# Starting a router's front inside the stage before it, in a six-stage mixture-of-experts kernel

## The diff under test

`EARLY = 3` groups of stage 3's front move into stage 2, whose object gets stage 3 as its `heir`. VectorE takes the statistics of groups 0 and 1 in pair 2 and those of group 2 in pair 3. GpSimd normalises the three groups and makes their lower parts; TensorE turns them into bank 7 at steps 1, 3 and 5 of pair 3 and makes the logits of the 12 tiles at step 7; ScalarE copies at steps 2, 4 and 6. ScalarE rounds the shared weights in pair 2, and GpSimd subtracts them. In stage 3 group 3 alone is left in the front; units 0 and 1 stand ahead of its turn on TensorE. There are now 12 shared units in the lead of stage 5 and 13 in that of stage 3 (`LATE = 1`), four and three behind. Steps of units stand at four places in the sort, and the moves begin one unit later (two in stage 3). Stage 5's front keeps its place.

```diff
-LEAD = 11
+EARLY = 3
+LATE = 1
@@ class Front
+    def early_rows(self, pool, g):
+        self.spread.gpsimd(pool, range(g, g + 1))
+        self.spread.wait(pool, g)
+        for q in range(GROUP):
+            ins = normalise(self.net.nc.gpsimd, self.net, self.rows(g)[:, q, :], g * GROUP + q)
+        ins.then_inc(self.early_xn, 1)
+    def early_turn(self, pe, g):
+        net = self.net
+        pe.wait_ge(self.early_xn, g + 1)
+        if g:
+            pe.wait_ge(self.early_xnT, g)
+        for q in range(GROUP):
+            ins = net.nc.tensor.transpose(net.bank[7][:, q * P:(q + 1) * P], self.rows(g)[:, q, :], net.ident[:, :])
+        ins.then_inc(self.early_xnT_psum, 1)
...
+        self.spread.vector(dve, first)
+        if first:
+            unit()
+        for g in range(first, groups):
+            if g + 1 < groups:
                 self.spread.vector(dve, g + 1)
@@ ExpertChoice.vector
+                if self.heir and i == 2 and e in (3, 6):
+                    dve.wait_ge(self.added.sem, self.added.at(1, 2))
+                    self.heir.front.early_statistics(dve, e // 3 - 1)
+                if self.heir and i == 3 and e == 0:
+                    dve.wait_ge(self.added.sem, self.added.at(2, 2))
+                    self.heir.front.early_statistics(dve, 2)
@@ ExpertChoice.later_pairs
         if self.weights:
+            g, front = self.net.nc.gpsimd, self.heir.front
+            for w in range(2):
+                self.weights.make_lower(pool, g, w, E)
+            for group in range(EARLY):
+                front.early_rows(pool, group)
             for e in range(E):
-                self.weights.make_lower(pool, self.net.nc.gpsimd, 1, e)
+                self.weights.make_lower(pool, g, 1, e)
+                if e in (3, 5, 7):
+                    front.early_lower_part(pool, (e - 3) // 2)
@@ ExpertChoice.scalar
+                if self.weights and i == 2 and e in (3, 5):
+                    act.wait_ge(*self.weights.loaded)
+                    self.weights.round_upper((e - 3) // 2, E)
+                if self.heir and i == 3 and e in (2, 4, 6):
+                    self.heir.front.early_copy(act, e // 2 - 1)
@@ ExpertChoice.tensor
+                if self.heir and i == 3 and e in (1, 3, 5):
+                    self.heir.front.early_turn(pe, e // 2)
+                if self.heir and i == 3 and e == 7:
+                    self.heir.front.early_logits(pe)
@@ TokenChoice.vector
-        self.token_choice(dve, chain, lambda: gated(0), lambda: step(0), lambda: step(1))
-        for i in range(2, 6):
-            step(i)
-            at_rows(i - 2)
-        self.block_experts(dve, chain)
-        step(6)
+        late = self.late
+        self.front.vector(dve, chain, lambda: gated(0))
+        self.token_choice(dve, chain, lambda i: unit(late + i))
+        for r in range(T * TOP // RING):
+            at_rows(r)
+            if r + 1 == T * TOP // RING:
+                self.block_experts(dve, chain)
+            step(late + 4 + r)
...
@@ TokenChoice.tensor
+            if self.front.early and i == 0:
+                self.front.turn(pe, T // GROUP - 1)
+            if self.front.early and i == 1:
+                self.front.group_logits(pe, T // GROUP - 1)
...
-            if i == 0:
+            if i == self.late:
                 count()
-            if 3 <= i < 3 + T * TOP // RING:
-                for c in range((i - 3) * RING, (i - 2) * RING):
+            r = i - 4 - self.late
+            if 0 <= r < T * TOP // RING:
+                for c in range(r * RING, (r + 1) * RING):
                     move(c)
```

187 lines of the change are left out of this document (115 added, 72 removed).

## The computation

```
x = x + 0.5 * L0_ffn(norm(x))     # stage 0, expert choice
x = x + L0_attn(norm(x))          # stage 1
x = x + 0.5 * L0_ffn(norm(x))     # stage 2, expert choice
x = x + 0.5 * L1_ffn(norm(x))     # stage 3, token choice
x = x + L1_attn(norm(x))          # stage 4
x = x + 0.5 * L1_ffn(norm(x))     # stage 5, token choice
```

```
probs = softmax(flat @ gate_W.T); top_v, top_i = top_k(probs, 2)
routed = sum over the 2 experts: gate * (silu(t @ w1) * (t @ w3)) @ w2
shared = the same form with one more set of weights, on every token
out = 0.5 * shared + 0.5 * routed
```

## The kernel as it stood

| | us |
|---|---|
| median of 3 runs | 1082.52 |
| lowest, highest | 1081.21, 1083.35 |
| profiled execution, its time | 1084.28 |
| its span | 1082.5 |
| mean granted TensorE clock | 0.907 |
| PE, DVE, ACT, POOL busy | 880.6, 699.1, 459.2, 290.6 |

### One profiled run, no edit

One profiled execution on the slowest core, in us unless ns is written; L12 is line 12 of the kernel. 1 busy time (PEld: TensorE's weight loads), 2 busy tenths in 40 slices (PEclk: granted clock), 3 DMA queues, 4 the chain that ended last, 5 costly groups with the idle time before them and its releaser, 6 DMA issues.

```text
span 1082.5 us, 21923 instructions
## 1 busy us (share of the span) xinstructions
PE 880.6 (81%) x7943; PEld 692.5 (64%) x7943; DVE 699.1 (65%) x2163; ACT 459.2 (42%) x806; POOL 290.6 (27%) x374
## 2 busy tenths in 40 slices
PE   2899946776779998589999945788887767999996
PEld 1778823444558787578888832444454446988885
DVE  5676566879775868764444448788888557444444
ACT  1332314666644236324555411445455532355552
POOL 5562001001405223105666301000000010266641
PEclk9999966999889999589999976889899867999999
DMA  8800000000000000101111020000000010011113
GB/s 235 255 1 1 2 0 2 2 2 2 2 2 2 1 2 2 40 1 35 42 46 40 17 78 1 1 2 2 1 2 1 2 39 1 17 46 42 47 26 117
DMA packets 27734, 31.26 MB, mean 29 GB/s; under 512 B 5999, under 2 KB 20214, under 8 KB 27632
## 3 DMA queue, kind: packets, MB, share of 16 engines
q1 hardware_dynamic: 22640, 20.55, 6.3%
q0 software_dynamic: 4992, 9.32, 3.2%
HBM read 22.51 MB, written 8.26 MB: 28 GB/s over the span
## 4 chain that ended last, share of the span: by engine, by line
PE 58%; DVE 29%; ACT 8%; issue 4%; POOL 1%; DMA 0%; DVEq 0%
PE bank L1278 9%; PE banks0to L1240 5%; PE banks0to L712 5%; DVE score_max L1491 4%; PE banks0to L1241 4%; PE banks0to L1242 4%; PE bank L1264 4%; PE banks0to L720 4%; PE bank L731 3%; PE bank L1762 3%; ACT stacks_and_choice L1674 2%; PE banks0to L1742 2%; PE banks0to L1747 2%; DVE expert_sum L477 2%; ACT hidden L1669 2%
## 5 line engine op out<-in xcount | busy, mean ns | idle before, releaser
L973 DVE TENSOR_TENSOR hidden<-silu_gate,banks0to 128x512 f32<-128x512 f32 x110 | 75.7, 688 | 151.2 <-PE banks0to L1242 149.8
L1687 ACT ACTIVATE normed_T<-banks0to 128x1024 f32<-128x1024 f32 x80 | 82.4, 1030 | 105.4 <-PE banks0to L1747 105.3
L1177 ACT COPY hidden<-bank 128x512 f32<-128x512 f32 x110 | 64.5, 587 | 140.3 <-PE bank L1264 140.3
L1278 PE MATMUL bank<-l_w,hidden 128*128 (+1 forms) x880 | 117.8, 277 | 2.7 <-ACT hidden L1177 2.7
L1278 PEld LDWEIGHTS bank<-l_w,hidden 128*128 128x128 f32 x880 | 110.3, 193 | 13.3 <-ACT hidden L1177 3.7
L1491 DVE TENSOR_REDUCE score_max<-banks0to 128x8 f32<-128x1024 f32 x80 | 97.7, 1221 | 20.2 <-PE banks0to L1747 17.8
L1140 POOL DMA_INDIRECT stacks_and_choice<-l_ffn_normed,v_tokens x78 | 75.7, 970 | 120.4 <-DVE v_tokens L1127 96.5
L1152 POOL DMA_INDIRECT l_ffn_results<-normed_T,v_tokens x78 | 78.4, 1005 | 74.2 <-DVE normed_T L994 41.0
L477 DVE SCALAR_TENSOR_TENSOR expert_sum<-bank,gate,expert_sum 128x128 f32<-128x128 f32 x224 | 63.0, 343 | 48.1 <-PE bank L731 46.3
L196 POOL TENSOR_TENSOR ln_rstd<-ln_var_eps,minus_half 128x4 f32<-128x4 f32 x24 | 24.7, 1027 | 241.3 <-DVE ln_var_eps L189 241.3
L1171 ACT ACTIVATE silu_gate<-banks0to 128x512 f32<-128x512 f32 x110 | 65.9, 599 | 41.9 <-PE banks0to L1242 39.9
(11 more groups left out here) (269 smaller groups left out, 1914.4 us busy)
## 6 DMA issues: line engine op xcount, KB each, us to landing
l_w<-in_L_ffn_w_e SPq DMA_DIRECT2D x2, 2048.0 KB, 13.8
stacks_and_choice<-l_ffn_results SPq DMA_DIRECT2D x8, 512.0 KB, 5.4
l_w<-in_L_ffn_w SPq DMA_DIRECT2D x1, 2048.0 KB, 10.3
l_ffn_normed<-stacks_and_choice SPq DMA_DIRECT2D x8, 256.0 KB, 2.3
stacks_and_choice<-l_ffn_normed,v_tokens POOLq DMA_INDIRECT x78, 2.5
l_ffn_results<-normed_T,v_tokens POOLq DMA_INDIRECT x78, 2.3
...
```

The source lines that it names most:

```text
L973: v.tensor_tensor(net.hidden[:, i % 2, :], net.sil[:, i % 2, :], net.bank[2 + i % 2], ALU.mult).then_inc(self.gated.sem, 1)
L1278: ins = mm(net.bank[5 + i % 2][:, 0:D], net.hiddenT[:, i % 2, f, :], w2, start=(f == 0), stop=(f == FT - 1))
L1687: nc.scalar.activation(net.pT[:, i % 2, :, :], net.scores[:, 1], ACT.Exp).then_inc(self.exps.sem, 1)
```

## On the chip

Run time went down by 0.93%.

| | before | changed kernel |
|---|---|---|
| median, first comparison | 1081.87 (4 runs) | 1071.91 (4 runs, 1070.31 to 1073.23) |
| median, second comparison | 1082.06 (12 runs) | 1070.12 (6 runs, 1066.93 to 1071.56) |
| span of the profiled execution | 1082.5 | 1068.9 |
| mean granted TensorE clock | 0.907 | 0.916 |

The ratio of the times is 0.9907 (95% interval 0.9884 to 0.9930) in the first comparison and 0.9887 (0.9863 to 0.9911) in the second. The forecast was 1069.5, in a range of 1063.5 to 1076: the change makes the kernel some 11 us faster, 1%. One run of the experiment e1, 1122.19 us at a granted clock of 0.794 (0.91 to 0.92 in the others), was in a slower state of the chip and is left out of e1's median.

The account below looks back on a forecast made before the run. Bound by VectorE's chain from stage 2's end to the first selector block. Gains 4.7 + 4.9 + 1.9 + 1.5 = 13.0 us off 1084.28, less 1.76 to the median: 1069.5; own range 1066 to 1073 (0.54), with rivals (a), (b) 1063.5 to 1076.

Parts of the forecast that it names:

- What bounds the kernel: End of stage 2 to first selector block: one VectorE chain (statistics, front, softmax, sort); shortening or filling it counts one to one.
- Part 1: Last pair of stage 2 grows by the added turns and logits: +3.5 us, bounds +1.7 and +5.5.
- rival (c): GpSimd's queue takes the place of VectorE's as the limit: 1075.5 if 6 us late, perhaps 1086; chance 0.07.
- The cover that I counted on for the statistics: Pairs 2 and 3: VectorE's waits of 0.2 us or more between sums hide the statistics, costed at nothing, at most 1.4 us.
- Part 2: Stage 2's final addition to the sort's start (MAX8): 11.4 us in place of 20.6, so 9.2 us less.
- Part 3: MAX8 to first selector block: +1.0 us for one more gating and two outputs; moves start 4.7 us earlier overall.
- Part 4: Two shared units leave stage 3's tail: 4.9 us gained of their 5.44, bounds 4.1 and 5.44.
- Part 5: Stage 5: one unit moves from tail to lead, 2.72 less 0.80 in the sort, 1.9 us gained.
- Part 6: Half clock after the stop before the moves, stages 3 and 5: 1.5 of 8.8 us regained, bounds 0 and 8.8.
- Rival (b): The stop before the moves gets short enough to keep the clock up in both stages: 5 to 7 us more, 1063.5; chance 0.13.
- Rival (a): Units in the sort bind TensorE at half clock and VectorE waits: 5 to 7 us less gain, 1075.5; chance 0.20.
- The outer bounds: Total gain with all the parts' bounds at their bad ends about 5 us, at their good ends 22.

Follow-up runs that it names:

- e1: Changed kernel with the early front undone: all four groups of stage 3's front after stage 2 again, finer sort kept; 1074.85 us, ratio 0.9935.
- e3: Changed kernel with VectorE's 13 opening semaphore increments at step 0 of pair 3 instead of after the addition; 1067.97 us, ratio 0.9874.
- e6: Changed kernel with a fifth unit in the sort of both stages, 13 lead units in both; 1065.79 us, ratio 0.9865.
- c1: Changed kernel with logits split six and six around the last combine, opening increments at pair 3's step 0, fifth unit in both sorts; 1059.38 us, ratio 0.9784.
- e0: The changed kernel run again, nothing edited; 1070.12 us, ratio 0.9887 to the kernel before.
- e4: Changed kernel with 12 lead units in stage 3 in place of 13, so four shared units behind the routed ones; 1070.56 us, ratio 0.9898.
- e5: Kernel before with LEAD 13 in place of 11 in both stages, none more before the moves; 1082.55 us, ratio 1.0011.
- c2: c1 with, in stage 3, unit 1 gated in the front's wait in place of the fifth unit in the sort; 1064.48 us, ratio 0.9821.

## Review

### Why the prediction was right, and where it was not

The time fell inside the forecast's own range, and what was forecast to carry it did: the front out of the chain, and more units before the moves. But single steps were off by up to 2 us either way, and that the sum came so near is in part luck. By its steps:

- **What bounds the kernel** was right: one chain on VectorE from the addition to the first selector block, with TensorE idle beside it. Whatever shortened it (e3) or filled it with units (e6, c1) counted nearly one to one.
- **Part 1, pair 3:** forecast +3.5 us (1.7 to 5.5), measured +4.7 and +5.5. Turns and logits were right: the `down` behind both starts 21.98 us after pair 2's addition, where I had 17.67 + 1.5 + 2.8. The mis-sized term is the clock behind the logits, which I had in the upper bound alone: the two last combines took 1.23 and 1.22 us for 0.71 and 0.72, and in e0 the `down` before them 1.92 for 1.14. The last combine so started 0.7 us later than my sum had it. Another 0.5 stands behind its start: 3.70 us to the end of the addition, where I had 3.2. That is the half clock again, and VectorE's last subtraction, 1.71 us in place of 0.71 beside the lower part that the change gives GpSimd. So GpSimd cost nothing by its own queue (3.7 us to spare, and rival (c) never came near), but not nothing by what it keeps VectorE from. The cover that I counted on for the statistics, a wait of 0.2 us between two sums, was not there before (VectorE's timeline has 1.89 us before the first sum, 0.27 before the last and no wait between); the turns gave it, 0.7 to 0.9 us, and pair 2, which holds two of the three statistics, grew by some 0.1 us in all.
- **Part 2, addition to MAX8:** forecast 11.4, measured 11.1 and 11.3, by another road, and so by luck. I had units 0 and 1 start at 435.7, right behind the last combine. The step that failed is that one: unit 0 waits for VectorE's opening increments, which stand behind the addition. So TensorE was idle 3.44 us before unit 0 and 0.36 before the turn, where I had 0 and 3.6. The turn came 5.74 us after the addition for my 4.0 (3.84 in e3, without the increments there); and from it to MAX8 it was 5.34 us for my 7.4, under even my lower bound of 6.26, as the turn behind the late units ran at full clock (0.66 us for 1.09). The two errors cancelled. In the kernel before, the same increments were the 1.26 us of idleness between the addition and the first subtraction, which its trace puts down to ScalarE; but ScalarE's first rounding had ended at 435.26, 0.61 us before.
- **Part 3, the sort:** forecast +1.0, measured +1.7 and +1.05. Moves 2.8 to 3.1 us earlier where I had 4.7; pair 3 is 1.6 of the difference.
- **Part 4, two units:** they were worth 5.44 us, but I said they leave the tail. e4 and e5 show that leaving it is worth nothing; they fill idle time before the moves. The landing of the results, which I put at 0.5, took back 1.5 to 1.9, so the term was 3.6 to 4.0 in place of 4.9.
- **Part 5, stage 5:** forecast 1.9, measured 1.7 (2.72 less 1.02 in the sort), and 0.5 of clock beside it.
- **Part 6, the clock:** forecast 1.5 for both stages; measured 3.65 and 2.15 in stage 3 (moves to last output less two units; 3.25 and 1.67 of it stand between the first and the second moves) and some 0.5 in stage 5. Rival (b) came half true: the clock stayed up at the moves of stage 3, where the stop was 2.1 to 2.4 us and not the 3 I had left. Rival (a) did not come: VectorE waited 0.57 us for TensorE in the changed kernel's whole sort, from MAX8 to the first selector block.

The sum came out since errors of both signs nearly cancelled: by the mean of the two executions -1.6 us in Part 1, -1.1 in Part 4, -0.4 in Part 3 and -0.2 in Part 5 against +2.0 in Part 6 and +0.2 in Part 2, which unrounded makes 11.8 of the 13.0. The outer bounds that I gave, 5 and 22 us, were added wrongly: the parts' own bounds make some 6 and 24.

The Trainium skill (TensorE: Matmul & The Clock Gate, What's actually happening) ties the clock to how busy the array has been. The runs agree only if busy means more than the absence of idle time: TensorE had none before the `down` that took 1.92 us in e0, only 24 matmuls of 8 columns. With 12 at a time around a combine (c1) the logits and the combine ran at full, but unit 0 behind them at half, again without idle time; in c2, with the same order, it ran at full. Why the one and not the other was not tried.

The Trainium skill (SBUF — State Buffer, Who interferes with whom) has a VectorE instruction with two SBUF inputs contend with a GpSimd one that reads SBUF. For two subtractions the trace agrees, 1.74 us in place of 0.69. For GpSimd's normalising it agrees only in part: VectorE's L995 at 414.33 took 0.69 us while the four L376 ran, which took 3.21 us, 0.80 each.

```profile
414.33 0.69 DVE L995 TENSOR_TENSOR l_w_float32r<-l_w,l_w_float32r 128x512 fp32r<-128x512 f32 x1
...
416.96 1.74 DVE L995 TENSOR_TENSOR l_w_float32r<-l_w,l_w_float32r 128x512 fp32r<-128x512 f32 x1
```

```profile
412.48 3.21 POOL L376 TENSOR_SCALAR special_values<-x_tokens,ln_mean_var,ln_rstd 128x128 f32<-128x128 f32 x4
415.66 4.17 POOL L995 TENSOR_TENSOR l_w_float32r<-l_w,l_w_float32r 128x512 fp32r<-128x512 f32 x3
```

Where the subtraction came first (c1, at 411.99), the normalisings begun inside it took 3.62 us in place of 3.21:

```profile
411.99 0.69 DVE L996 TENSOR_TENSOR l_w_float32r<-l_w,l_w_float32r 128x512 fp32r<-128x512 f32 x1 [1.07 <-issue]
```

```profile
412.14 3.62 POOL L376 TENSOR_SCALAR special_values<-x_tokens,ln_mean_var,ln_rstd 128x128 f32<-128x128 f32 x4
```

The 0.7 to 1.5 us that the rule would have put on pair 3 through the normalisings are therefore not part of its growth; what VectorE lost in the changed kernel it lost beside GpSimd's subtractions, of weights and of the groups' lower parts.
